# Mixture-attention heads: where the weighted sum over experts is made, and where the masks stand in TensorE's order

## The chip, the cores and the metric

The kernel runs on one Trainium2 chip with eight NeuronCores. All eight run the same program. Core c works on sequence c // 2 of the four and writes 128 of its 256 rows; there is no exchange between cores, so each pair computes the layers of one sequence twice and splits only what can be split by rows. A core has TensorE (matmuls, PE in the profile), VectorE (DVE), ScalarE (ACT), GpSimd (POOL) and a queue for DMAs that is issued from SyncE (SP). SBUF is the working memory, PSUM the memory into which matmuls write: eight banks of 2 KB in each of 128 partitions.

The metric is the device time of the slowest core, in microseconds (us).

## The reference, cut to what matters

The network is six residual blocks: a state-space layer, a rotary cross attention, a low-rank mixture, an attention whose heads have six experts each, a feature attention, and a mixture of 32 experts with two shared ones. The change is in the fourth:

```
H, D, R, S, K = 8, 32, 6, 2, 2          # heads, width, experts of a head, always-on experts, chosen experts
DV = 2 * D
q, k, v = x @ Wq, x @ Wk, x @ Wv        # v: [b, t, H, DV]
rw = ...                                # [R, b, t, H]: 2 experts always on, 2 of the other 4 by a top-2, else 0
mask = (rw != 0)
qe, ke, ve = (q, k through each expert's D x D matrix; v as it is), each times mask
attn = softmax(qe ke^T / sqrt(D))       # for every expert r and head h
o = sum over r of rw[r] * (attn[r] @ ve[r])
y = (o * silu(x @ Wg)) @ Wo
```

So for each of the 8 heads there are 6 attentions of 128 own queries against 256 keys, and their 6 outputs of 64 columns are weighted by rw and divided by the softmax's sum. The six outputs and the six sums lie side by side in one PSUM bank: 6 x (64 + 1) = 390 of 512 columns.

## The kernel before, in words

Every engine has its own instruction stream, and the streams meet at semaphores. Each producing instruction raises its engine's counter by one; `Keys.step` numbers the steps, `Keys.ready` gives the number to wait for. PSUM banks are handed out in rotation by `Keys.take`: whoever takes a bank waits until the step that freed its last holder. Work of the head stage takes from six banks (STREAM_BANKS), the weighing from the two others (VALUE_BANKS). Within a rotation, the order of the calls is thus the order of the banks.

The head stage (`mom_heads` on each engine) is written out by hand. For head h the steps are:

- masks(h), PE: 4 matmuls bring the key masks into a bank (`mom_masks`, from the tile `kept`, which POOL fills).
- keys(h), DVE (`mom_keys`, line 1729): masks x raw keys; POOL casts the result to bf16 (line 2043).
- max(h), PE: 6 bf16 matmuls of rough scores into 3 banks; DVE takes the maxima (line 1737, 3 reductions of 512 columns).
- turn_max(h), PE: one transpose of the maxima (line 1210); ACT negates them (line 734); 3 small DMAs lay them out as rows (line 468). The same SP queue issues 3 loads of expert weights behind the rows of each head.
- scores(h), PE: 12 matmuls in float32 (24 in the trace); shift(h), PE: 3 matmuls that add the rows; ACT takes the exponentials (line 726, 3 of 512 columns).
- weigh(h), PE: 24 matmuls (48 in the trace) of the exponentials with the values, into the head's bank `("ao", h)`, which is one of the two VALUE_BANKS.
- combine(h), DVE (`mom_combine`): the reciprocal of the six sums (line 1745), times rw (line 1746), times the 6 x 64 outputs (line 1747), and the sum over the six (line 1750) into `AO`.

PE's loop step n runs scores(n), shift(n), max(n + 2), masks(n + 3), for n = 2 the raw keys of heads 6 and 7, weigh(n - 1) and turn_max(n + 2). DVE's loop step n runs the maxima of n + 2, keys(n + 3) and combine(n - 1). Matmuls of an identity tile stand in places as fillers (`keep_warm`); they write into a bank that is overwritten afterwards. WARM_AEM says how many stand ahead of the masks of which head, WARM_AEK of the raw keys, WARM_AM of turn_max. Once six of eight heads are combined, a gate multiplies them (line 1781), PE turns them (line 828), and the last two follow. Lines 809, 828 and 1210 are helpers or single calls that record matmuls of many places; the operands tell them apart: `identb,kept` is masks, `w_fexp` 32x128 scores, `area,onesb` shift, `area` 32x256 bf16 max, `area` 128x65 weigh, `identb` 128x512 fillers, `area,w_mamba` 32x256 raw keys.

Of the kernel before, what the change touches and what calls it, by code (L numbers as in the profile page):

```python
# [15 lines left out]
ALU = mybir.AluOpType  # L16
ACT = mybir.ActivationFunctionType
AX = mybir.AxisListType

CORES = 8  # L20
P = 128
# [32 lines left out]
AH, AD, AR, AS = 8, 32, 6, 2  # L54
AV = 64
VW = AV + 1
# [29 lines left out]
    vector=("231111100001101111220000010111210000111000001100132130000000000000000000011111111111111110111100"  # L86
            "010100101001011111011011"),
# [9 lines left out]
WARM_SHIFT, WARM_AM = 3, {1: 4, 7: 3}  # L97
WARM_AEK = {4: 2, 6: 3}
WARM_AT = {1: 2}
WARM_AEM = {4: 1, 5: 2}  # L100

ANGLES, HALVED = 3, 2

# [82 lines left out]
def build(nc, plan, io, out):  # L186
    with ExitStack() as ctx:
# [43 lines left out]
        def view(s, at, shape, dt=F32):  # L231
            size = words(shape[1:]) // (1 if dt == F32 else 2)
            assert at + size <= AREA[s], (at, shape)
            v = area[s][0:shape[0], at:at + size]
            return shaped(v if dt == F32 else v.bitcast(dt), shape[1:])
# [4 lines left out]
        b = Bufs()  # L240
# [77 lines left out]
        b.ANT = [view(0, 11472 + 64 * k, [AR, P], BF16) for k in range(2)]  # L318
        b.AMX = view(0, 11728, [P, AR])
        b.CO = view(0, 11736, [P, AR])  # L320
        b.TMP = view(0, 11744, [P, AR, AV])
        b.AQO = view(0, 12160, [P, KD, P])
        b.APT = [view(1, 16384 + 1536 * k, [P, RH, ARP, NT, P]) for k in range(2)]
        b.AG = view(1, 19456, [P, AH * AV])
# [473 lines left out]
        def _(pe):  # L798
            K = Keys(plan, did, psum)
# [375 lines left out]
            def mom_masks(h):  # L1175

                ps = take(("aem", h))
                if h == 0:
                    stay_warm(ps, "aem")
                keep_warm(ps, WARM_AEM.get(h, 0))  # L1180
                pe.wait_ge(*K.ready("pool" if h else "vector", ("kept", h)))
                for e in range(ARP):
                    for i in range(NT):
                        last = mm(ps[0:RH * AD, e * T + i * P:e * T + (i + 1) * P],
                                  kept[h % HSLOTS][:, i, RH * e:RH * (e + 1), :].rearrange("p r d -> p (r d)"),
                                  identb[:, :])
                last.then_inc(*K.step("tensor", ("aem", h)))
# [62 lines left out]
            def mom_heads():  # L1250

                mom_masks(1)
                ps = take("ag", VALUE_BANKS)
                pe.wait_ge(*K.ready("pool", "own_turned"))
                mm(ps, b.ATO[:, 0, :], w_ag[:, 0, :], True, False)
                mom_turn_max(0)
                mm(ps, b.ATO[:, 1, :], w_ag[:, 1, :], False, True).then_inc(*K.step("tensor", "ag"))
                mom_masks(2)
                for n in range(AH):
                    mom_scores(n)  # L1260
                    if n == 0:
                        mom_max(1)
                        later = take(("aeq", 2), VALUE_BANKS)
                        keep_warm(later, WARM_SHIFT)
                    mom_shift(n)
                    if n == 0:
                        mom_turn_max(1)
                        mom_masks(3)
                    if n + 2 < AH:
                        mom_max(n + 2)  # L1270
                    if n >= 1 and n + 3 < AH:
                        mom_masks(n + 3)
                    if n == 0:
                        mom_raw_keys(4, 2)
                        mom_queries(4, later)
                    if n == 2:
                        mom_raw_keys(6, 2)
                    if n >= 1:
                        mom_weigh(n - 1)
                    if n + 2 < AH:  # L1280
                        mom_turn_max(n + 2)
                turn_rows("aoF_first", b.AO[:, 0:A_FIRST * P], K.ready("vector", "a_gated_first"))
                mom_weigh(AH - 1)

                pe.wait_ge(*K.ready("scalar", "aoF_first"))
                ps = take("aout", BANKS)
                for k in range(A_FIRST):
                    mm(ps[:, 0:D], b.AYT[:, k, :], w_ao[:, k, :], k == 0, False)
# [51 lines left out]
        def _(dve):  # L1340
            K = Keys(plan, did, psum)

            def chain(instruction, name=None, frees=None):

                instruction.then_inc(*K.step("vector", name, frees))
                dve.wait_ge(*K.last("vector"))
# [395 lines left out]
            def mom_combine(h):  # L1742
                dve.wait_ge(*K.ready("tensor", ("weighed_a", h)))
                ps = shaped(K.bank(("ao", h))[:, 0:AR * VW], (AR, VW))
                chain(nc.vector.reciprocal(b.CO[:, :], ps[:, :, AV]))
                chain(nc.vector.tensor_tensor(b.CO[:, :], b.CO[:, :], b.RWO[:, h, :], ALU.mult))
                chain(nc.vector.tensor_tensor(b.TMP[:, :, :], ps[:, :, 0:AV],
                                              b.CO[:, :].unsqueeze(2).broadcast_to([P, AR, AV]), ALU.mult),
                      frees=("ao", h))
                nc.vector.tensor_reduce(b.AO[:, h * AV:(h + 1) * AV], b.TMP[:, :, :].rearrange("p r c -> p c r"), AX.X,  # L1750
                                        ALU.add).then_inc(*K.step("vector"))

            def mom_heads():
                mom_keys(0)
# [454 lines left out]
```

## Time and profile before

| | |
|---|---|
| time before, median of 3 runs | 261.2 us (259.93 to 262.14) |
| the profiled execution's own time | 260.85 us |
| its span on the slowest core (core 3) | 259.1 us |
| spans of the 8 cores | 254.9 to 259.1 us |
| mean granted TensorE clock of the cores | 0.964 to 0.980 |
| busy on core 3: PE, DVE, ACT, POOL | 230.7 (89%), 178.4 (69%), 100.5 (39%), 69.1 (27%) us |
| chain that ended last: PE, DVE, issue, POOL, ACT, DMA | 72%, 11%, 5%, 5%, 4%, 2% |

The span runs from a core's first instruction to its last; the execution's time has 1.7 us around it. The head stage is the stretch from about 157 us to 201 us of core 3. Busy shares are averages over the whole program and say nothing yet of a stage: DVE is 69% busy over the span but near 100% between 180 and 190 us, where 5 us hold 4.90 us of its work.

Times of rows count from the start of the span of the core that the view names. "x3" is three instructions merged into a row; what stands in square brackets is how long the engine was idle just before, and what ended it.

### The profile page before, as it was taken

Reading aid. Unit: us, or ns where it says so; the run is one execution under the profiler, and the core shown is the slowest. Engines: PE = TensorE matmul, PEld = TensorE weight load, DVE = VectorE, ACT = ScalarE, POOL = GpSimd, SP = SyncE. Lnnn points to the kernel's source line nnn. Section 1 sums busy time; section 2 is a strip of 40 time slices with the busy share of each in tenths; the row PEclk is TensorE's granted clock in tenths of the full one; section 3 lists DMA queues with packets and bytes.
Section 4 is the critical chain, followed back from the end, with each engine's and each line's share of the span. In section 5 each row is a group of like instructions: output and inputs, shape, how many; then the busy total and the mean of one; then the engine's idle time right before and its main releaser. Section 6 shows DMA issues by size and latency. Waiting matters only on the chain.

```text
span 259.1 us, 6144 instructions; the slowest of 8 cores (254.9 to 259.1 us)
## 1 busy us (share of the span) xinstructions
PE 230.7 (89%) x2315; PEld 182.6 (70%) x2315; DVE 178.4 (69%) x504; ACT 100.5 (39%) x235; POOL 69.1 (27%) x116
## 2 busy tenths in 40 slices
PE   6599797789986869799999998989899889999994
PEld 2387585689855557577879664567777479999993
DVE  1488867535579967413687677796978448997786
ACT  2445533233037657388322265554343122222220
POOL 1438963740047000002020333374531000000000
PEclk9869979999999979799999999999999999999999
DMA  6699900000000009100000002766775002870000
GB/s 155 164 292 275 311 21 4 1 0 3 0 0 3 2 29 325 40 4 3 0 3 1 0 4 59 252 242 196 271 270 186 0 0 67 278 266 4 4 0 20
DMA packets 6877, 24.31 MB, mean 94 GB/s; under 512 B 1344, under 2 KB 1600, under 8 KB 6336
## 3 DMA queue, kind: packets, MB, share of 16 engines
q1 hardware_dynamic: 6560, 22.43, 27.2%
q10 hardware_dynamic: 288, 1.49, 2.1%
q8 instruction: 19, 0.31, 0.5%
q14 instruction: 10, 0.08, 0.1%
HBM read 23.70 MB, written 0.13 MB: 92 GB/s over the span
## 4 chain that ended last, share of the span: by engine, by line
PE 72%; DVE 11%; issue 5%; POOL 5%; ACT 4%; DMA 2%; POOLq 0%; ACTq 0%; DVEq 0%
PE psum L809 67%; DVE area L1577 4%; PE psum L828 2%; DMA X<-in_x_dram 2%; DVE area L1737 1%; PE psum L950 1%; DVE H L1869 1%; ACT area L726 1%; POOL area L1960 1%; POOL area L2054 1%; POOL small_work L1906 1%; POOL area L1965 1%; PE psum L1064 1%; DVE area L1432 1%; DVE area L1561 1%
## 5 line engine op out<-in xcount | busy, mean ns | idle before, releaser
L809 PE MATMUL psum<-area 128*64 128x65 f32 (+7 forms) x1248 | 94.7, 265 | 6.5 <-ACT area L588 2.3
L809 PEld LDWEIGHTS psum<-area 128*64 128x64 f32 (+5 forms) x1248 | 78.3, 140 | 21.2 <-issue 5.8
L1906 POOL TENSOR_TENSOR small_work<-small_work,pw 128x1 f32<-128x1 f32 (+1 forms) x16 | 9.2, 577 | 91.5 <-DVE small_work L1352 85.7
L809 PE MATMUL psum<-identb 128*128 128x512 bf16 x69 | 20.8, 424 | 3.8 <-POOL identb L2123 2.0
L1577 DVE TENSOR_REDUCE area<-psum 128x2 f32<-128x512 f32 x32 | 19.9, 675 | 3.6 <-PE psum L809 3.5
L785 ACT ACTIVATE area<-psum 128x128 f32<-128x128 f32 x34 | 9.4, 278 | 33.4 <-PE psum L809 32.3
L636 ACT ACTIVATE area<-psum 128x512 f32<-128x512 f32 x32 | 17.5, 599 | 8.3 <-PE psum L809 8.3
L1869 DVE SCALAR_TENSOR_TENSOR H<-psum,area,H 128x256 f32<-128x256 f32 x32 | 15.5, 484 | 1.2
L809 PE MATMUL psum<-AT,w_mamba 128*128 128x128 f32 x128 | 15.6, 278 | 0.7 <-ACT AT L499 0.7
L1737 DVE TENSOR_REDUCE area<-psum 128x2 f32<-128x512 f32 x24 | 15.0, 681 | 1.7 <-PE psum L809 1.7
L726 ACT ACTIVATE area<-psum 128x512 f32<-128x512 f32 x24 | 12.6, 598 | 9.1 <-PE psum L809 9.1
L809 PEld LDWEIGHTS psum<-AT,w_mamba 128*128 128x128 f32 x128 | 14.8, 192 | 1.5 <-ACT AT L499 1.0
L809 PEld LDWEIGHTS psum<-identb 128*128 128x128 bf16 x69 | 6.7, 106 | 11.7 <-issue 3.2
L809 PE MATMUL psum<-w_mamba,area 128*128 128x256 f32 (+1 forms) x56 | 12.7, 369 | 2.1 <-DVE area L1486 1.5
L809 PEld LDWEIGHTS psum<-AT,w_w_in 128*128 128x128 f32 x80 | 12.9, 247 | 2.0 <-issue 1.5
L588 ACT COPY area<-psum 96x1024 bf16<-96x1024 bf16 x12 | 11.6, 1008 | 6.1 <-PE psum L950 6.1
L1861 DVE SCALAR_TENSOR_TENSOR area<-area,psum 128x128 f32<-128x128 f32 x34 | 9.7, 284 | 5.7 <-ACT area L785 5.4
L809 PE MATMUL psum<-AT,w_w_in 128*128 128x128 f32 (+1 forms) x80 | 13.2, 334 | 0.0
L809 PEld LDWEIGHTS psum<-w_mamba,area 128*128 128x128 f32 x56 | 9.8, 190 | 3.9 <-DVE area L1486 1.8
L1425 DVE SCALAR_TENSOR_TENSOR area<-psum,w_small,area 128x128 f32<-128x128 f32 (+3 forms) x36 | 10.7, 344 | 1.1 <-ACT area L521 0.7
L950 PEld LDWEIGHTS psum<-identb,area 128*96 128x96 bf16 x128 | 8.5, 126 | 3.4 <-issue 2.0
L2054 POOL TENSOR_TENSOR area<-area 128x256 f32<-128x256 f32 x16 | 9.5, 613 | 5.1 <-PE psum L809 5.1
(283 smaller groups left out, 376.3 us busy)
## 6 DMA issues: line engine op xcount, KB each, us to landing
area<-in_experts_dram SPq DMA_DIRECT2D x31, 384.0 KB, 4.6
w_mamba<-in_mamba_dram SPq DMA_DIRECT2D x1, 2816.0 KB, 14.9
w_mamba<-in_mom_dram SPq DMA_DIRECT2D x1, 2440.0 KB, 12.4
w_fexp<-in_fexp_dram SPq DMA_DIRECT2D x1, 2056.0 KB, 22.6
w_w_in<-in_w_in_dram ACTq DMA_DIRECT2D x1, 1288.0 KB, 9.0
w_w_in<-in_experts_dram SPq DMA_DIRECT2D x3, 384.0 KB, 4.6
w_ctx<-in_ctx_dram SPq DMA_DIRECT2D x1, 512.0 KB, 5.1
w_rot<-in_rot_dram SPq DMA_DIRECT2D x1, 512.0 KB, 15.8
```

Source lines behind the costliest of these rows:

```text
L588: nc.scalar.copy(t, shaped(K.bank(name).bitcast(BF16), (XG, P))[0:XROWS, :, :]).then_inc(*K.step("scalar", name, frees=name))
L636: nc.scalar.activation(slot_of(i, p).rearrange("p k e t -> p (k e t)"), K.bank(("xt", i, p)), ACT.Exp, scale=XD ** -0.5).then_inc(*K.step( ...
L726: nc.scalar.activation(b.APT[h % 2][:, g, :, :, :].rearrange("p e k t -> p (e k t)"), K.bank(("at", h, g)), ACT.Exp, scale=AD ** -0.5).the ...
L809: return nc.tensor.matmul(out, lhsT, rhs, start=first, stop=last)
L950: last = nc.tensor.transpose(ps[0:XROWS, own_of(h)], src[:, g * XG + h, :], identb[:, :])
L1425: nc.vector.scalar_tensor_tensor(out=x, in0=ps[:, at + begin:at + P], scalar=cw[:, c, TAPS - 1 - n:TAPS - n], in1=x, op0=ALU.mult, op1=ALU ...
L1577: nc.vector.tensor_reduce(b.MX[:, i, h:h + 2], shaped(K.bank(("xs", i, g, p)), (2, T)), AX.X, ALU.max).then_inc(*K.step("vector", ("x_max" ...
L1737: nc.vector.tensor_reduce(b.AMX[:, ARP * g:ARP * (g + 1)], shaped(K.bank(("as", h, g)), (ARP, T)), AX.X, ALU.max).then_inc(*K.step("vector ...
L1861: chain(nc.vector.scalar_tensor_tensor(out=b.EHH[at][:, :], in0=b.ETH[n % 3][:, :], scalar=1.0, in1=ps[:, 0:P], op0=ALU.add, op1=ALU.mult))
L1869: nc.vector.scalar_tensor_tensor(out=b.XO, in0=K.bank(("expert_down", n))[:, 0:D], scalar=share, in1=b.XO, op0=ALU.mult, op1=ALU.add).then ...
L1906: nc.gpsimd.tensor_tensor(out, base, pw[:, 0:out.shape[-1]], ALU.pow).then_inc(*K.step("pool", name))
L2054: nc.gpsimd.tensor_tensor(b.VM[h % 2][:, k, :, 0:AV], b.AV[:, k, h, 0:AV].unsqueeze(1).broadcast_to([P, AR - AS, AV]), b.MK[:, k, h, AS:AR ...
```

## The change

Three things are edited.

1. `mom_combine` works in the head's PSUM bank. The reciprocal goes into 6 free columns of the bank (390 to 395) and no longer into the SBUF tile `CO`; the product with rw reads them there; the product with the 6 x 64 outputs is written over its own input; and the sum over the six reads the bank, with a step of 65 columns, where before it read the SBUF tile `TMP` with a step of 64. `TMP` goes away. The bank becomes free at the sum, no longer at the product.
2. In PE's loop masks(n + 3) stands behind weigh(n - 1), no longer ahead of it (and of the raw keys at n = 2). It concerns n = 1 to 4.
3. The fillers ahead of the masks of heads 4 and 5 (1 and 2 matmuls) are gone.

```
-WARM_AEM = {4: 1, 5: 2}
+WARM_AEM = {}
...
-        b.TMP = view(0, 11744, [P, AR, AV])
...
                     if n + 2 < AH:
                         mom_max(n + 2)
-                    if n >= 1 and n + 3 < AH:
-                        mom_masks(n + 3)
                     if n == 0:
                         mom_raw_keys(4, 2)
                         mom_queries(4, later)
...
                     if n >= 1:
                         mom_weigh(n - 1)
+                    if n >= 1 and n + 3 < AH:
+                        mom_masks(n + 3)
                     if n + 2 < AH:
                         mom_turn_max(n + 2)
...
                 ps = shaped(K.bank(("ao", h))[:, 0:AR * VW], (AR, VW))
-                chain(nc.vector.reciprocal(b.CO[:, :], ps[:, :, AV]))
-                chain(nc.vector.tensor_tensor(b.CO[:, :], b.CO[:, :], b.RWO[:, h, :], ALU.mult))
-                chain(nc.vector.tensor_tensor(b.TMP[:, :, :], ps[:, :, 0:AV],
-                                              b.CO[:, :].unsqueeze(2).broadcast_to([P, AR, AV]), ALU.mult),
-                      frees=("ao", h))
-                nc.vector.tensor_reduce(b.AO[:, h * AV:(h + 1) * AV], b.TMP[:, :, :].rearrange("p r c -> p c r"), AX.X,
-                                        ALU.add).then_inc(*K.step("vector"))
+                inverse = K.bank(("ao", h))[:, AR * VW:AR * (VW + 1)]
+                chain(nc.vector.reciprocal(inverse, ps[:, :, AV]))
+                chain(nc.vector.tensor_tensor(b.CO[:, :], inverse, b.RWO[:, h, :], ALU.mult))
+                chain(nc.vector.tensor_tensor(ps[:, :, 0:AV], ps[:, :, 0:AV],
+                                              b.CO[:, :].unsqueeze(2).broadcast_to([P, AR, AV]), ALU.mult))
+                nc.vector.tensor_reduce(b.AO[:, h * AV:(h + 1) * AV], ps[:, :, 0:AV].rearrange("p r c -> p c r"), AX.X,
+                                        ALU.add).then_inc(*K.step("vector", frees=("ao", h)))
```

PE's order at loop step n = 2, before: from the scores of head 2 to the transpose of the maxima of head 4.

```order
L809 MATMUL psum<-w_fexp 128x128 x12
L809 MATMUL psum<-area,onesb 128x512 x3
L809 MATMUL psum<-area 128x256 x6
L809 MATMUL psum<-identb 128x512 x2
L809 MATMUL psum<-identb,kept 96x128 x4
L809 MATMUL psum<-identb 128x512 x3
L809 MATMUL psum<-area,w_mamba 96x256 x4
L809 MATMUL psum<-area 64x65 x24
L1210 MATMUL psum<-ident,area 6x128
```

The same loop step now:

```order
L808 MATMUL psum<-w_fexp 128x128 x12
L808 MATMUL psum<-area,onesb 128x512 x3
L808 MATMUL psum<-area 128x256 x6
L808 MATMUL psum<-identb 128x512 x3
L808 MATMUL psum<-area,w_mamba 96x256 x4
L808 MATMUL psum<-area 64x65 x24
L808 MATMUL psum<-identb,kept 96x128 x4
L1209 MATMUL psum<-ident,area 6x128
```

The two fillers are gone, the masks stand behind the 24 matmuls of the weighing, and the bank that the masks used to take is now taken by the raw keys of head 6.

DVE's order at the same loop step, before: maxima, keys, the four instructions of the combining, and the next maxima.

```order
L1737 TENSOR_REDUCE area<-psum 128x2 x3
L1729 TENSOR_TENSOR w_fexp<-psum,area 96x512
L1745 RECIPROCAL area<-psum 128x6
L1746 TENSOR_TENSOR area<-area 128x6
L1747 TENSOR_TENSOR area<-psum,area 128x384
L1750 TENSOR_REDUCE area<-area 128x64
```

And now:

```order
L1736 TENSOR_REDUCE area<-psum 128x2 x3
L1728 TENSOR_TENSOR w_fexp<-psum,area 96x512
L1745 RECIPROCAL psum<-psum 128x6
L1746 TENSOR_TENSOR area<-psum,area 128x6
L1747 TENSOR_TENSOR psum<-psum,area 128x6x64
L1749 TENSOR_REDUCE area<-psum 128x64
```

Nothing moved on DVE; all four instructions of the combining touch the bank, and none has two inputs in SBUF any more.

## Rows read from the trace of the kernel before

**Rows 1.** Chain in order of time, core 3: start us, us, what.

```profile
188.63 1.89 DVE area L1737 x3
```

**Rows 2.** Timeline of PE, core 3: start us, us, what, idle before and its end.

```profile
168.57 0.39 PE L809 MATMUL psum<-identb 128*128 128x512 bf16 x1 [0.45 <-ACT area L726]
...
169.11 1.62 PE L809 MATMUL psum<-area 128*64 128x65 f32 x48
170.66 0.27 PE L1210 MATMUL psum<-ident,area 128*6 128x128 f32 x1
...
172.92 0.60 PE L809 MATMUL psum<-identb 128*128 128x512 bf16 x2 [0.46 <-ACT area L726]
...
173.99 0.81 PE L809 MATMUL psum<-identb 128*128 128x512 bf16 x3 [0.24 <-ACT area L726]
174.73 1.11 PE L809 MATMUL psum<-area,w_mamba 32*96 32x256 f32 x8
175.76 1.62 PE L809 MATMUL psum<-area 128*64 128x65 f32 x48
177.31 0.27 PE L1210 MATMUL psum<-ident,area 128*6 128x128 f32 x1
...
186.02 0.27 PE L1210 MATMUL psum<-ident,area 128*6 128x128 f32 x1 [0.29 <-DVE area L1737]
...
187.44 1.97 PE L809 MATMUL psum<-area 32*128 32x256 bf16 x54
...
190.56 0.27 PE L1210 MATMUL psum<-ident,area 128*6 128x128 f32 x1 [0.40 <-DVE area L1737]
```

**Rows 3.** Timeline of DVE, core 3, heads 3 to 7.

```profile
168.21 1.89 DVE L1737 TENSOR_REDUCE area<-psum 128x2 f32<-128x512 f32 x3 [1.01 <-PE psum L809]
...
177.43 0.20 DVE L1745 RECIPROCAL area<-psum 128x6 f32<-128x6 f32 x1 [2.23 <-PE psum L809]
...
179.47 1.87 DVE L1737 TENSOR_REDUCE area<-psum 128x2 f32<-128x512 f32 x3
...
181.86 0.18 DVE L1745 RECIPROCAL area<-psum 128x6 f32<-128x6 f32 x1
...
184.00 1.88 DVE L1737 TENSOR_REDUCE area<-psum 128x2 f32<-128x512 f32 x3
...
188.63 1.88 DVE L1737 TENSOR_REDUCE area<-psum 128x2 f32<-128x512 f32 x3
```

**Rows 4.** The combining's four lines, core 3: duration ns min/median/max, first and last start.

```profile
L1745 DVE RECIPROCAL area<-psum x8: 182/196/197, 170.8 to 198.8; 128x6 f32<-128x6 f32 x8
L1746 DVE TENSOR_TENSOR area<-area x8: 166/376/615, 171.1 to 199.0; 128x6 f32<-128x6 f32 x8
L1747 DVE TENSOR_TENSOR area<-psum,area x8: 557/557/558, 171.4 to 199.2; 128x384 f32<-128x384 f32 x8
L1750 DVE TENSOR_REDUCE area<-area x8: 805/822/861, 172.0 to 199.8; 128x64 f32<-128x384 f32 x8
```

**Rows 5.** Groups of DVE by form, core 3: count, busy us, mean ns of one, idle before.

```profile
L1737 DVE TENSOR_REDUCE area<-psum 128x2 f32<-128x512 f32 x24 | 15.0, 681 | 1.7 <-PE psum L809 1.7
L1781 DVE TENSOR_TENSOR area<-area 128x384 f32<-128x384 f32 x1 | 0.6, 557 | 0.0
```

**Rows 6.** Timeline of ACT, core 3: the exponentials of head 2.

```profile
172.27 1.57 ACT L726 ACTIVATE area<-psum 128x512 f32<-128x512 f32 x3 [1.03 <-PE psum L809]
```

**Rows 7.** Timeline of POOL, core 3.

```profile
186.54 0.61 POOL L2043 CAST area<-w_fexp 96x512 bf16<-96x512 f32 x1 [2.33 <-DVE w_fexp L1729]
```

**Rows 8.** An earlier stage of core 3: timeline of PE.

```profile
105.08 1.55 PE L809 MATMUL psum<-area 128*32 128x128 f32 x31 [1.45 <-issue]
```

**Rows 9.** Windows, core 3: us, busy PE, PEld, DVE, ACT, POOL, PEclk, DMA share, GB/s.

```profile
106.00:111.00 5.00, 5.00 (x67) 3.54 (x67) 1.84 (x4) 2.15 (x4) 0.00 (x0) 0.66 0.01 3
```

**Rows 10.** Timeline of PE, core 0: transpose of head 7's maxima, and its shift.

```profile
187.78 0.27 PE L1210 MATMUL psum<-ident,area 128*6 128x128 f32 x1 [0.31 <-DVE area L1737]
...
192.68 0.39 PE L809 MATMUL psum<-area,onesb 1*128 1x512 bf16 x3 [0.66 <-DMA area<-area]
```

## The prediction, on record before the changed kernel ran

> **What bounds the kernel now.** The page first: PE is 89% busy and 72% of the chain, DVE 11% of the chain. That names no stage, so I read the chain in order of time through the head stage. There it leaves PE: the maxima of DVE stand in it [rows 1], and PE's transposes wait for them at 186.02 and 190.56 [rows 2]. The two timelines show a hand-over. At loop steps 1 and 2 **PE** is the bound. It waits twice for exponentials that free a bank (0.45 us ahead of the masks of head 4, 0.46 us ahead of those of head 5), once more ahead of the raw keys (0.24 us), and DVE idles 2.23 us for it until 177.43 [rows 2, 3]. From 177.43 to 190.5 **DVE** is the bound: maxima, keys and combining follow one another without a gap, one head in 4.53 and 4.63 us (179.47, 184.00, 188.63) [rows 3]. After the last maxima, from the transpose at 190.56 on, PE paces again with scores and weighings. So PE time saved at steps 1 and 2 counts until DVE takes over, and DVE time saved counts for the three combinings up to the last maxima, and for the last one at the end, which PE awaits.
>
> **What the combining costs now.** From start to start it takes 179.47 - 177.43 = 2.04 us, then 184.00 - 181.86 = 2.14; maxima and keys take 181.86 - 179.47 = 2.39, so the third is 4.63 - 2.39 = 2.24 [rows 3]. Three of its four lines are steady; line 1746, six elements, takes 0.17 to 0.61 us [rows 4]. Its long instance, which starts at about 186.6, lies beside a POOL cast of 0.61 us from 186.54 [rows 7]. The Trainium skill (SBUF — State Buffer, "Who interferes with whom") has a VectorE instruction with two SBUF inputs wait for GpSimd instructions that read SBUF; the trace agrees.
>
> **Edit 1, term by term.**
>
> - Reciprocal, now written to PSUM: 0.20 us as before [rows 4].
> - Product with rw: one input in PSUM. I take 0.19, between the free minimum of line 1746 (0.17) and the reciprocal, which also reads six columns of a bank (0.20) [rows 4]. Saved: nothing where POOL is idle, 0.3 to 0.4 where it was in the way.
> - Product with the outputs, in place. Nothing in this trace has DVE write to PSUM. Lower bound 0.557: line 1781 takes that with all operands in SBUF, line 1747 with one in PSUM [rows 4, 5], so the memory has not mattered. Upper bound: reading and writing one bank take turns, 384 more accesses at 1.02 ns (681 ns for 512 columns, less the 0.16 that six elements take [rows 4, 5]), 0.95 us. I take 0.56, the nearer row.
> - The sum, now from PSUM with a step of 65 columns. From SBUF with a step of 64 it takes 0.82 [rows 4]; in-order maxima from PSUM run at 1.02 ns per element, so 384 would take 0.39 + 0.16 = 0.55 [rows 5]. The 0.27 between is the price of the order. Bounds: 0.55, if a bank doesn't charge it; 1.09, if it charges it twice. I take 0.82, since the instruction, shape and order are line 1750's and only the memory changes, which cost line 1747 nothing.
>
> The Trainium skill (PSUM — Partial Sum Buffer, "Specifications") says that any non-contiguous pattern slows matmuls markedly, with 8-byte lines, where SBUF (SBUF — State Buffer, the note on cachelines) has 16-byte ones and charges for each new line. By that rule the sum keeps at least its surcharge; by in-order rows alone it would lose it, which is the first rival.
>
> New combining, start to start: 0.23 + 0.22 + 0.59 + 0.74 = **1.78 us** (durations plus the gaps of 0.03; the next maxima start 0.08 before the sum ends). The bank is freed one instruction later, at no cost: weigh(h) takes the bank of head h - 2, whose combining is over a period earlier.
>
> **Edits 2 and 3, walked through.**
>
> Step 1: PE's idle 0.45 us, the filler (0.22) and the masks (0.54 - 0.22 = 0.32) no longer stand ahead of weigh(0), which has all it needs and starts at 168.1 instead of 169.11 [rows 2]. Weighing takes 1.55 to the next instruction, masks 0.32: 170.0. Then the transpose at 170.66 wants the maxima of head 3, done at 168.21 + 1.89 = 170.10 [rows 3]. So it goes at 170.15: **0.51 us** earlier; DVE cuts off the rest.
>
> Step 2: the bank that the masks of head 5 waited for now goes to the raw keys, and those two banks come free with the first two exponentials. The exponentials run from 172.27 [rows 6], now 171.76, so PE waits once, from 171.9 to 172.85. Three fillers (174.73 - 173.99 = 0.74) are left ahead of the raw keys (175.76 - 174.73 = 1.03); then weighing 1.55, masks 0.32 [rows 2]: 172.85 + 0.74 + 1.03 + 1.55 + 0.32 = 176.5, against 177.31. **0.8 us** earlier on PE. But keys(5) on DVE stood on masks that came early, and DVE then idled; now they come at 176.5, keys take 0.6, and combine(1), queued behind them, starts at 177.2 instead of 177.43. The move passes only **0.23 us** to DVE: that wait takes most of what PE gained. POOL's cast of these keys ends at 177.9, just as PE wants it. Steps 3 and 4: the masks are done 0.4 to 0.6 us before DVE asks; no cost.
>
> DVE chain from 177.2: 178.98, + 2.39, + 1.78 = 183.15 (was 184.00), + 2.39 + 1.78 = 187.3 (was 188.63). PE has the rough scores ready: from one transpose (186.02) to the last of them (187.44) 1.4 us [rows 2], so for the last maxima by 186.6. Sum: 0.23 of the move, then 2.04 - 1.78 = 0.26, 0.36, 0.46 of the three combinings: **1.3 us** at the transpose of 190.56. Behind it PE's order is unchanged. The last combining meets no POOL work, so it stays within 0.02 us. POOL's own work and ACT's have slack throughout.
>
> **Sum:** -1.3 us on the profiled execution, 260.85 to 259.55. The median is 0.35 above it, so I forecast 261.2 - 1.3 = **259.9 us**. All cores have the same stage, so the slowest gains like the rest.
>
> **The rivals.**
>
> A. *The bank takes the strided sum at its in-order rate* (0.55). For: PSUM and SBUF are charged alike in order, and the surcharge may be SBUF's alone. Against: it is a price of the order in the only row that has it [rows 4]. Three combinings give 0.8 more, less 0.1 for rough scores that come too late, the last one 0.27: -2.3, **258.9 us**. Chance 0.28.
>
> B. *Working in the bank is dear*: product 0.95, sum 1.09, 0.66 us more per combining at four places in series: -1.3 + 2.6 = +1.3, **262.5 us**, slower than before. Break-even is 0.33 us more per combining. For: no row has DVE write to PSUM. Against: PSUM reads cost nothing extra. Chance 0.10.
>
> C. *The clock falls.* The longest wait of PE in the stage grows to 0.95 us at 171.9, and three fillers are gone. Earlier, TensorE stood idle 1.45 us until 105.08 [rows 8], and the stretch behind it was granted 0.66 of full speed over 5 us, part of it at 1.2 GHz [rows 9]: 0.34 x 5 = 1.7 us lost at most. Against: 0.95 is shorter, work lies on both sides. -1.3 + 1.7: **261.6 us**. Chance 0.08.
>
> D. *Rows come late.* On core 0 the shift of head 7 comes 192.68 - 187.78 = 4.9 us after its transpose, the last 0.66 of it waiting for the small DMAs [rows 10]; core 3 needs no such wait. Heads that follow faster push those rows against the expert loads issued in the same queue. It takes 0.7 to 1.3: **260.5 us**. Chance 0.14.
>
> My forecast keeps 0.40.
>
> **How the numbers follow.** A measurement of this kernel tells about 1%, 2.6 us: its three runs spread by 2.2. The forecast, C and D lie inside it, and so do A (-2.3) and B (+1.3) at their centre. Below 258.6 falls a third of A and little of the rest, and what my walk misses: faster 0.15. Above 263.8 only B together with C: slower 0.05. Same 0.80. The range takes in A and most of B and 0.4 us of scatter at either end: 258.5 to 262.2.
>
> **What would show it.** Line 1749 at 0.82 (0.55 is A, above 1 is B); line 1747 at 0.56; line 1746 at 0.19 beside POOL work; PE's 0.45 us wait gone at step 1, one wait of about 0.95 at step 2; keys(5) on DVE now waiting for PE's masks; maxima of heads 6 and 7 following at 4.2 us; granted clock 1.00 through the stage; shift of head 7 waiting for DMA or not. The forecast is wrong if DVE's period doesn't shrink, or if the last transpose of maxima moves by much less or more than 1.3 us.

## The result, and the profile after

| | before | after |
|---|---|---|
| median of 20 runs each, same chip, taken in turns | 260.96 us | 262.66 us |
| ratio, 95% interval | | 1.0073 [1.0047, 1.0099] |
| profiled execution, its span on the slowest core | 260.85, 259.1 us | 264.14, 262.4 us |
| spans of the 8 cores | 254.9 to 259.1 us | 254.5 to 262.4 us |
| head stage, mean of 8 cores | 44.50 us | 46.56 us |
| head stage, lowest to highest core | 44.1 to 45.0 us | 42.5 to 50.5 us |

The kernel became **1.9 us slower** (0.0073 x 261), where 1.3 us faster was forecast; 262.66 also lies above the range. Ratios leave out executions in which all cores of one die ran some per cent longer at a lower clock, medians keep them, and since the profiled execution of e8_fill_loads2 is of this kind (cores 2 and 3), its stage below is the mean of the six other cores.

"Head stage" is, here and below, the time from the transpose of head 0's maxima to the last transpose of the combined outputs, read from TensorE's timeline of each core. Before, all cores need about the same. After, core 2 is the fastest and core 5 the slowest (view of the cores: span and mean granted clock):

```profile
core 2: 254.5 us, clock 0.965
...
core 5: 262.4 us, clock 0.954
```

The combining did what it was meant to do, and more. The four lines on core 5, which answer to [rows 4]:

```profile
L1745 DVE RECIPROCAL psum<-psum x8: 189/192/204, 167.7 to 202.3; 128x6 f32<-128x6 f32 x8
L1746 DVE TENSOR_TENSOR area<-psum,area x8: 164/164/166, 168.0 to 202.5; 128x6 f32<-128x6 f32 x8
L1747 DVE TENSOR_TENSOR psum<-psum,area x8: 567/567/567, 168.2 to 202.7; 128x384 f32<-128x384 f32 x8
L1749 DVE TENSOR_REDUCE area<-psum x8: 558/558/559, 168.8 to 203.3; 128x64 f32<-128x384 f32 x8
```

The sum fell from 822 to 558 ns, the six-element product from a median of 376 to 164 ns, and the large product rose by only 10 ns. On a core where nothing else went wrong this shows. TensorE on core 2, loop steps 2 and 3 (start, duration, what, idle before; to be held against [rows 2]):

```profile
167.37 0.27 PE L1209 MATMUL psum<-ident,area 128*6 128x128 f32 x1 [0.22 <-DVE area L1736]
...
170.26 0.81 PE L808 MATMUL psum<-identb 128*128 128x512 bf16 x3 [1.00 <-ACT area L725]
171.00 1.10 PE L808 MATMUL psum<-area,w_mamba 32*96 32x256 f32 x8
172.03 1.62 PE L808 MATMUL psum<-area 128*64 128x65 f32 x48
...
173.84 0.27 PE L1209 MATMUL psum<-ident,area 128*6 128x128 f32 x1
...
178.23 0.27 PE L1209 MATMUL psum<-ident,area 128*6 128x128 f32 x1 [0.33 <-DVE area L1736]
...
182.16 0.27 PE L1209 MATMUL psum<-ident,area 128*6 128x128 f32 x1 [0.19 <-DVE area L1736]
```

From transpose to transpose it takes 6.47, 4.39 and 3.93 us, where it was 6.65, 4.18 and 4.53; over the stage core 2 needs 42.48 us, 2.0 less than the mean before. Only one core of eight ran so. The same places on core 5, the slowest:

```profile
167.26 0.27 PE L1209 MATMUL psum<-ident,area 128*6 128x128 f32 x1 [0.22 <-DVE area L1736]
...
169.21 0.39 PE L808 MATMUL psum<-area,onesb 1*128 1x512 bf16 x3 [0.55 <-DMA area<-area]
...
170.86 1.44 PE L808 MATMUL psum<-identb 128*128 128x512 bf16 x3 [1.04 <-ACT area L725]
172.23 2.02 PE L808 MATMUL psum<-area,w_mamba 32*96 32x256 f32 x8
174.18 2.87 PE L808 MATMUL psum<-area 128*64 128x65 f32 x48
176.98 0.66 PE L808 MATMUL psum<-identb,kept 128*96 128x128 bf16 x4
177.44 0.40 PE L1209 MATMUL psum<-ident,area 128*6 128x128 f32 x1
...
193.12 1.17 PE L808 MATMUL psum<-w_fexp 32*128 32x128 f32 x24
196.75 0.39 PE L808 MATMUL psum<-area,onesb 1*128 1x512 bf16 x3 [2.46 <-DMA area<-area]
```

Two things stand there. **First**, after the wait of 1.04 us every matmul takes 1.6 to 1.8 times as long as on core 2: fillers 1.44 for 0.81, raw keys 2.02 for 1.10, weighing 2.87 for 1.62, masks 0.66 for 0.42. These four differences make 3.0 us, and the step takes 10.18 us instead of 6.47 (0.55 of it the wait at 169.21). The granted clock says the same, in the view of windows (after the times and the length: busy us and count of PE, PEld, DVE, ACT and POOL, then mean clock, DMA share, GB/s), core 5 first and core 2 second:

```profile
168.00:180.00 12.00, 10.32 (x138) 6.69 (x136) 5.30 (x12) 3.73 (x8) 6.14 (x10) 0.72 0.62 199
...
168.00:180.00 12.00, 10.50 (x216) 7.79 (x211) 8.81 (x20) 4.91 (x11) 8.21 (x14) 1.00 0.83 267
```

0.72 over 12 us is 3.4 us at full rate lost; part of the stretch ran at 1.2 GHz, the lower of the two levels. Before, no core's clock fell in this stage. After, it fell at this step on **six of eight** (0, 3, 4, 5, 6, 7), at 168.7 to 171.6 us, and their step took 9.2 to 10.4 us; it took 6.43 and 6.47 on cores 1 and 2. Of the two longest, 10.18 and 10.39 us on cores 5 and 7, 0.55 and 1.13 us are waits for rows of head 2. **Second**, the rows of heads 6 and 7 come late: 2.46 us on core 5, 0.96 to 1.63 on five others, where it was at most 0.86 on four cores before ([rows 10] is one of them). Behind such a wait core 5 falls to half clock a second time (198.2 us), and core 1, spared at step 2, for the first (190.0 us). SP's queue on core 5 shows what those rows stand behind:

```profile
188.22 1.40 SPq L453 DMA_DIRECT2D area<-in_experts_dram  x3
190.42 2.16 SPq L467 DMA_DIRECT2D area<-area  x3
192.63 1.39 SPq L453 DMA_DIRECT2D w_w_in<-in_experts_dram  x3
```

The rows of head 7 (three small DMAs, issued from 190.42 on) go out 2.2 us after three expert loads of 384 KB in the same queue, and are waited for until 196.75. The chain of the page shows the new waits as DMA, 2% before:

```profile
PE 73%; DVE 9%; DMA 5%; issue 4%; ACT 4%; POOL 3%; SPq 1%; POOLq 0%; ACTq 0%; DVEq 0%
```

Against before, core 5's stage is 6.3 us longer (50.5 for 44.1): about +3.7 in the step with the half clock (0.55 of it rows of head 2), +3.0 and +1.2 around the rows of head 7, -1.6 for what the change gained.

### The profile page after: what moved, and what is told of

Read it like the earlier page. It is cut to its first block, busy times and chain, and to the rows that moved or that the text cites. A ratio compares the mean times of both kernels' runs of the same rounds, so it can differ in the third digit from the quotient of the medians.

```text
span 262.4 us, 6140 instructions; the slowest of 8 cores (254.5 to 262.4 us)
## 1 busy us (share of the span) xinstructions
PE 233.3 (89%) x2312; PEld 184.7 (70%) x2312; DVE 174.7 (67%) x504; ACT 100.6 (38%) x235; POOL 69.2 (26%) x116
## 4 chain that ended last, share of the span: by engine, by line
PE 73%; DVE 9%; DMA 5%; issue 4%; ACT 4%; POOL 3%; SPq 1%; POOLq 0%; ACTq 0%; DVEq 0%
PE psum L808 68%; DVE area L1576 4%; DMA area<-area 3%; PE psum L827 2%; PE psum L949 1%; DMA X<-in_x_dram 1%; DVE H L1868 1%; POOL area L1959 1%; SPq L467 1%; POOL small_work L1905 1%; POOL area L1964 1%; DVE area L1431 1%; DVE area L1560 1%; PE psum L1063 1%; ACT AT L498 0%
## 5 line engine op out<-in xcount | busy, mean ns | idle before, releaser
L808 PE MATMUL psum<-area 128*64 128x65 f32 (+7 forms) x1248 | 95.8, 270 | 6.1 <-ACT area L587 2.3
L808 PEld LDWEIGHTS psum<-area 128*64 128x64 f32 (+5 forms) x1248 | 79.8, 146 | 21.3 <-issue 5.9
L949 PE MATMUL psum<-identb,area 128*96 128x128 bf16 x128 | 9.2, 224 | 1.9 <-POOL area L1993 1.1
```

The costliest lines, as they stand in the source:

```text
L808: return nc.tensor.matmul(out, lhsT, rhs, start=first, stop=last)
L949: last = nc.tensor.transpose(ps[0:XROWS, own_of(h)], src[:, g * XG + h, :], identb[:, :])
```

## The experiments

The theory after the result: the combining gains; the wait of 1.0 us that edits 2 and 3 leave in one piece lets the clock fall; and heads that follow faster run into the expert loads. Rivals: the move of the masks is dear in itself, or the in-bank combining disturbs the others. Each ratio is against the kernel before on the same chip (its medians: 261.15, 260.98 and 262.37 us for the three chips). "Falls" counts cores whose clock fell at loop step 2; cores 1 and 5 of after and cores 1 and 3 of e2_order (183.3 and 183.7 us) also fell later. "Rows" are the waits for rows of heads 5 to 7.

| kernel | edits 1, 2, 3 | beside them | ratio [95%] | stage, mean | falls | rows, us |
|---|---|---|---|---|---|---|
| before | | | 1 | 44.50 | 0 | 0.3 to 0.9 on 4 cores |
| after | 1, 2, 3 | | 1.0073 [1.0047, 1.0099] | 46.56 | 6 | 0.4 to 2.5 on 6 |
| e1_bank | 1 | | 0.9983 [0.9933, 1.0034] | 44.04 | 0 | 0.4 to 1.3 on 5 |
| e2_order | 2, 3 | | 1.0121 [1.0054, 1.0188] | 47.09 | 6 | 0.4 to 0.8 on 3 |
| e9_order_warm | 2 | | 1.0101 [1.0068, 1.0135] | 46.39 | 3 | 0.4 to 0.9 on 6 |
| e10_no_warm | 3 | | 1.0061 [1.0021, 1.0102] | 44.84 | 1 | 0.3 to 1.1 on 5 |
| e3_fill | 1, 2, 3 | fillers in the wait | 0.9955 [0.9911, 0.9998] | 43.85 | 0 | 0.2 to 1.0 on 7 |
| e4_loads | 1, 2, 3 | loads of head 6 later | 0.9995 [0.9955, 1.0035] | 45.60 | 7 | 0.2 to 0.6 on 3 |
| e5_fill_loads | 1, 2, 3 | both | 0.9988 [0.9954, 1.0022] | 43.34 | 1 | none |
| e8_fill_loads2 | 1, 2, 3 | fillers; loads of heads 5, 6 later | 0.9881 [0.9814, 0.9949] | 43.61 of 6 cores (42.3 to 42.4 on 3) | 1 | none |
| e11_bank_loads2 | 1 | loads of heads 5, 6 later | 0.9904 [0.9864, 0.9944] | 43.03 | 0 | none |
| e12_before_loads2 | | loads of heads 5, 6 later | 0.9983 [0.9955, 1.0011] | 44.11 | 0 | none |
| e13_bank_spread | 1 | loads spread | 0.9949 [0.9915, 0.9984] | 43.26 | 0 | none |
| e14_fill_spread | 1, 2, 3 | fillers; loads spread | 0.9906 [0.9871, 0.9940] | 42.41 | 0 | none |

**The edits one by one.** e1_bank is the kernel before with edit 1, the new `mom_combine`:

```
-                chain(nc.vector.tensor_tensor(b.TMP[:, :, :], ps[:, :, 0:AV],
+                chain(nc.vector.tensor_tensor(ps[:, :, 0:AV], ps[:, :, 0:AV],
```

> The kernel before with edit 1 alone (scaling and sum in the head's bank); masks and fillers stand as before. Clock theory (the slowdown comes from TensorE's longer wait at loop step 2, after which its clock falls to half on six of eight cores): no new wait here, so no stretch at half clock near the raw keys of head 6, combining 1.5 us in place of 2.0 to 2.2, and 259.5 us against 261.0 of before, less what late rows of head 7 take. Rival (work in the bank itself is what costs, by holding banks or disturbing PE): no faster than before, 261 to 263 us.

Measured: 0.9983 [0.9933, 1.0034], no clock falls, the mean stage 0.5 us shorter. In-bank combining disturbs nobody. On core 4 the DVE timeline shows what limits the gain:

```profile
172.96 0.20 DVE L1745 RECIPROCAL psum<-psum 128x6 f32<-128x6 f32 x1 [2.39 <-PE psum L808]
...
174.75 1.89 DVE L1736 TENSOR_REDUCE area<-psum 128x2 f32<-128x512 f32 x3 [0.19 <-PE psum L808]
...
178.91 1.89 DVE L1736 TENSOR_REDUCE area<-psum 128x2 f32<-128x512 f32 x3 [0.18 <-PE psum L808]
```

With the short combining DVE waits for PE ahead of each maxima, and heads follow at 4.17 us, not at 3.9: PE's own masks, which wait 0.45 us for an exponential in each step, have become the bound. Late rows came on top, up to 1.25 us on five cores. And there is a third kind of wait, which no core had before. TensorE on core 4, which had no late rows:

```profile
175.10 0.42 PE L808 MATMUL psum<-identb,kept 128*96 128x128 bf16 x4 [0.45 <-ACT area L725]
...
187.97 1.04 PE L808 MATMUL psum<-area 128*64 128x65 f32 x29 [0.53 <-issue]
```

The second row stands in the middle of the 48 matmuls of a weighing: TensorE stood still for 0.53 us with no semaphore to wait for, and for as long again at 193.61. Such waits, called issue waits below, of 0.2 to 1.1 us stand in the stage on one to four cores of the nine other kernels, after among them, and on no core of before, e2_order, e9_order_warm, e11_bank_loads2 and e12_before_loads2. What causes them is open.

e2_order is edits 2 and 3 with the old combining.

```
-WARM_AEM = {4: 1, 5: 2}
+WARM_AEM = {}
...
+                    if n >= 1 and n + 3 < AH:
+                        mom_masks(n + 3)
```

> The kernel before with edits 2 and 3 alone (masks behind the weighing, their fillers gone); the combining works in SBUF as before. Clock theory: most cores show the clock at half speed for some us at loop step 2, with two to four us more between the transposes of the maxima of heads 3 and 4 than without it, and the time is 262.5 to 264.5 us, since edit 1's gain is missing. Rival (the bank is what costs): 259.5 to 261 us, as the walk of the prediction has it for the moved masks.

Measured: 1.0121 [1.0054, 1.0188], the highest ratio of all, though from four executions and with an interval that overlaps those of after and e9_order_warm. TensorE on core 1 shows the wait and the half clock without any in-bank work:

```profile
169.64 1.44 PE L809 MATMUL psum<-identb 128*128 128x512 bf16 x3 [1.00 <-ACT area L726]
171.00 2.02 PE L809 MATMUL psum<-area,w_mamba 32*96 32x256 f32 x8
172.96 2.87 PE L809 MATMUL psum<-area 128*64 128x65 f32 x48
```

So the fall belongs to the order, not to the bank. There is a second, smaller price: on core 2, whose clock did not fall, the stage is still 44.39 us against 44.12 to 44.26 on undelayed cores before. The masks that come late cost a DVE that has a long combining to do behind them (the step from head 4 to head 5 takes 5.06 us, was 4.18).

e9_order_warm keeps the fillers (`WARM_AEM = {4: 1, 5: 2}`) and moves only the masks; e10_no_warm has the old order and only takes the fillers away (`WARM_AEM = {}`).

> The kernel before with the masks moved behind the weighing and their fillers kept (1 and 2, right ahead of the masks). If the wait of step 2 is what the clock answers to (one wait of 1.0 us where there were two of 0.46 and 0.24 with work between), the half clock appears here as well on most cores, and the time is 262 to 264 us. If the missing fillers are the cause, the clock stays at full speed and the time is 260.5 to 261.5 us.

> The kernel before with edit 3 alone: the three fillers ahead of the masks of heads 4 and 5 gone, the masks in their old place. If the number of fillers decides over the clock, several cores show half clock at step 2 and the time is 261.5 to 263; if the one long wait that the new order makes decides, the clock stays at full speed and the time is that of before, within 0.5 us.

Measured: 1.0101 [1.0068, 1.0135] and 1.0061 [1.0021, 1.0102]. Moving the masks alone leaves a wait of 0.88 us and gives falls on three cores, where it was expected on most; on cores without a fall the step from head 4 to 5 is 5.07 us, as in e2_order. TensorE on core 2 of e9_order_warm:

```profile
171.78 1.17 PE L809 MATMUL psum<-identb 128*128 128x512 bf16 x3 [0.88 <-ACT area L726]
172.88 2.02 PE L809 MATMUL psum<-area,w_mamba 32*96 32x256 f32 x8
```

Taking the fillers away alone leaves seven of eight cores at 43.9 to 45.2 us. The eighth fell, and was the slowest of its execution. TensorE on core 7 of e10_no_warm:

```profile
169.59 0.39 PE L809 MATMUL psum<-area,onesb 1*128 1x512 bf16 x3 [0.29 <-DMA area<-area]
...
170.66 0.42 PE L809 MATMUL psum<-identb,kept 128*96 128x128 bf16 x4 [0.46 <-ACT area L726]
...
171.73 1.23 PE L809 MATMUL psum<-identb 128*128 128x512 bf16 x3 [0.65 <-ACT area L726]
172.89 2.02 PE L809 MATMUL psum<-area,w_mamba 32*96 32x256 f32 x8
```

Three shorter waits of 1.4 us together, the first one for late rows, were followed by the same fall. The two waits that stand there on all cores (0.45 and 0.65 us) left the clock at full speed on the seven others, though together they are longer than the one of 1.00 us. So the loss from taking the fillers away alone (neither of the two expected outcomes) came in the profile from a single core, and the metric is set by such a core.

**The wait filled.** e3_fill is the kernel after with four fillers in the wait of loop step 2. They write into the bank that the weighing takes next, which is free already, so they wait for nothing:

```
                     if n == 2:
+                        early = take(("ao", n - 1), VALUE_BANKS)
+                        keep_warm(early, 4)
                         mom_raw_keys(6, 2)
                     if n >= 1:
-                        mom_weigh(n - 1)
+                        mom_weigh(n - 1, early)
```

> The changed kernel with 4 fillers into the weighing's bank, which are issued while PE waits at step 2 for the exponentials (0.88 us of the wait of about 1.0); nothing is later by it. Clock theory: clock at full speed through step 2 on all cores, transpose of head 4's maxima about 6.5 us after that of head 3, time 2 to 3 us less than the changed kernel: 259.5 to 260.7. Row theory (the rows of head 7 arrive late behind the expert loads, whatever the clock): 262 or more, the wait ahead of head 7's shift grows by what was won.

Measured: 0.9955 [0.9911, 0.9998]: the loss of the change has become a small gain. TensorE on core 5, and under it that core's window as for the kernel after:

```profile
166.73 1.88 PE L808 MATMUL psum<-identb 128*128 128x512 bf16 x7
168.54 1.10 PE L808 MATMUL psum<-area,w_mamba 32*96 32x256 f32 x8
...
171.38 0.27 PE L1209 MATMUL psum<-ident,area 128*6 128x128 f32 x1
```

```profile
168.00:180.00 12.00, 11.29 (x237) 8.57 (x235) 8.92 (x19) 4.89 (x11) 6.86 (x11) 1.00 0.69 225
```

The wait is gone, and the step takes 6.42 us where it took 10.18. The four fillers cost nothing (6.42 to 6.47 us with and without them on cores that keep their clock and have no late rows), and the granted clock is 1.00. No core fell. The mean granted clock over all cores and all executions that count in the ratios shows that this is not one profile's luck: on this chip it is 0.972 before, 0.971 in e1_bank, 0.963 in e2_order, 0.967 in e4_loads (next) and 0.974 in e3_fill. What stays are late rows: 0.97 and 0.42 us on core 4, up to 0.98 on six others.

**The rows moved out of the way.** e4_loads is the kernel after with the expert loads that stood behind the rows of head 6 issued behind those of head 7.

```
+                if h == AH - 2:
+                    continue
-                for n in range(SLOTS * h // AH, SLOTS * (h + 1) // AH):
+                for n in range(SLOTS * (h - (h == AH - 1)) // AH, SLOTS * (h + 1) // AH):
                     load_expert(n)
```

> The changed kernel with the three expert loads of head 6 issued behind the rows of head 7, no longer ahead of them. Row theory: the DMA wait ahead of head 7's shift, 0 to 2.5 us on the cores of the changed kernel, goes to zero, and the time falls by 1 to 1.5 us to about 261.3. Clock theory: the stretch at half clock at step 2 stays on most cores, so the time stays above that of before (261.0).

Measured: 0.9995 [0.9955, 1.0035], 0.8% better than the kernel after, although the clock fell on seven cores. On core 0 the shift of head 7 no longer waits for its rows:

```profile
192.56 1.17 PE L810 MATMUL psum<-w_fexp 32*128 32x128 f32 x24
193.55 0.39 PE L810 MATMUL psum<-area,onesb 1*128 1x512 bf16 x3
```

So late rows were the second part of the loss: moving them out of the way gave back 0.8%, filling the wait 1.2%. e5_fill_loads joins both edits.

> The changed kernel with both: 4 fillers in the wait of step 2, and the loads of head 6 behind the rows of head 7. Clock and row theory together: no half clock at step 2, no DMA wait ahead of the shift of head 7 (about 5.9 us from the last transpose of maxima to the first of the gated rows), the stage about 1.5 us shorter than with the fillers alone (43.9 us on average, 42.3 expected), time 258.5 to 260. Rival (the rows are only moved: a wait returns at the shift of head 6, or the time is set elsewhere): no better than the fillers alone.

Measured: 0.9988 [0.9954, 1.0022]; the sum of both gains was expected and did not come. Its profile has a mean stage of 43.34 us, better than e3_fill, but two cores that wait for rows of head 2, and one of them fell although the fillers were there. TensorE on core 3:

```profile
170.40 0.39 PE L810 MATMUL psum<-area,onesb 1*128 1x512 bf16 x3 [0.74 <-DMA area<-area]
...
170.95 2.85 PE L810 MATMUL psum<-identb 128*128 128x512 bf16 x7
```

Moving head 6's loads does not touch the rows of head 2, so this explains one core of one execution, not why the kernel is no better than e3_fill. Four of its cores also have issue waits, 0.79 us together on core 7. Over the executions that count in the ratios, the mean span of a core is 1.4 us shorter than before in both kernels, but the slowest core is 0.3 us faster in e5_fill_loads and 1.6 us in e3_fill. The rest stays open. Two more ways to place the loads were tried. In e8_fill_loads2 the loads of heads 5 and 6 both wait for the rows of head 7; e11_bank_loads2 has this with edit 1 alone, e12_before_loads2 has it alone:

```
+                if 5 <= h < AH - 1:
+                    continue
-                for n in range(SLOTS * h // AH, SLOTS * (h + 1) // AH):
+                for n in range(SLOTS * (5 if h == AH - 1 else h) // AH, SLOTS * (h + 1) // AH):
```

> As the kernel with fillers and moved loads, but the loads of heads 5 and 6 both stand behind the rows of head 7. Row theory: the waits ahead of the shift of head 6 (up to 1 us on single cores) go too, stage 42.3 us on all cores, 258.5 to 259.5 us. Rival: the last expert weights come too late for the last stage, which then waits for DMA; slower than with the loads of head 6 alone moved.

> The kernel before with edit 1 alone and the expert loads of heads 5 and 6 behind the rows of head 7. Row theory: edit 1 alone gained 1.9 us up to the last transpose of maxima and lost about 0.9 of it (on average over cores) to late rows; without that loss the stage takes 42.9 us, and the time is 259.2 to 260 us. Rival (edit 1 is worth nothing for the end): 261 us, as with edit 1 alone.

> The kernel before, whose only change is that the expert loads of heads 5 and 6 stand behind the rows of head 7. It shows how much of the gain with edit 1 and moved loads is the loads' own. Row theory: before, four of eight cores waited 0.3 to 0.9 us for the rows of head 7; these waits go, the stage takes 44.1 us on every core against 44.1 to 45.0, and the time falls by 0.3 to 0.6 us, to 260.5. Rival (the moved loads are the whole gain): 259 us or less.

Measured: 0.9881 [0.9814, 0.9949] (from three executions), 0.9904 [0.9864, 0.9944] and 0.9983 [0.9955, 1.0011]. The loads alone are worth at most half a per cent: without other edits the stage is 44.11 us on every core, which is what undelayed cores had anyway. With edit 1 six cores come to 42.9 us (TensorE on core 1 of e11_bank_loads2: the transpose and the shift of head 7, with no wait between them):

```profile
185.21 0.27 PE L1211 MATMUL psum<-ident,area 128*6 128x128 f32 x1
...
189.28 0.39 PE L810 MATMUL psum<-area,onesb 1*128 1x512 bf16 x3
```

That is 1.2 us less than e12_before_loads2: what edit 1 is worth when its gain reaches the end. 0.97 us of it stand at the last transpose of maxima (32.67 us after the first, for 33.64), not the 1.9 that the expectation took. In e1_bank only 0.5 us of it was left in the mean: late rows of heads 5 to 7 took 0.5 us of it (0.3 before), issue waits 0.2. e8_fill_loads2 had its one fall on core 7, behind 1.39 us for rows of head 2:

```profile
169.64 0.39 PE L810 MATMUL psum<-area,onesb 1*128 1x512 bf16 x3 [1.39 <-DMA area<-area]
...
172.66 2.02 PE L810 MATMUL psum<-area,w_mamba 32*96 32x256 f32 x8
```

To spare head 2 as well, the last two kernels spread the 24 loads as 3, 2, 3, 4, 3, 0, 0, 9 over the eight heads: e13_bank_spread with edit 1 alone, e14_fill_spread with all edits and the fillers.

```
+EXPERTS_BY = (0, 3, 5, 8, 12, 15, 15, 15, 24)
...
-                for n in range(SLOTS * h // AH, SLOTS * (h + 1) // AH):
+                for n in range(EXPERTS_BY[h], EXPERTS_BY[h + 1]):
```

> Edit 1 alone, and the 24 expert loads spread as 3, 2, 3, 4, 3, 0, 0, 9 over the rows of heads 0 to 7 (before: 3 behind each). Row theory: the waits of 0.3 to 0.5 us ahead of the shift of head 2, which single cores showed with edit 1 and the loads of heads 5 and 6 moved, go as well, stage 42.9 us on all cores; time as there or up to 0.3 us less, 258.4 to 258.9. Rival: four loads behind head 3 make the rows of head 4 late, and it is slower than that kernel.

> The whole change (all three edits), with 4 fillers in the wait of step 2 and the loads spread as 3, 2, 3, 4, 3, 0, 0, 9. Clock and row theory: with neither half clock nor late rows the stage takes 42.3 us on every core, 0.6 us less than with edit 1 alone, time 257.8 to 258.6. Rival (the moved masks are worth nothing even so, or the clock falls on single cores when the rows of head 2 are late): no faster than edit 1 alone with the same loads.

Measured: 0.9949 [0.9915, 0.9984] and 0.9906 [0.9871, 0.9940]. e14_fill_spread has no fall and no late row, and seven cores need 42.3 to 42.4 us. TensorE on core 5, the eighth, which needs 43.2 us and has an issue wait of 0.39 us later:

```profile
167.57 1.88 PE L809 MATMUL psum<-identb 128*128 128x512 bf16 x7
169.38 1.11 PE L809 MATMUL psum<-area,w_mamba 32*96 32x256 f32 x8
```

e13_bank_spread was expected to be as fast as e11_bank_loads2 or a little faster; it came out slower, but the two intervals overlap. Three of its cores have a longer step between heads 4 and 7, and two of them an issue wait there; TensorE on core 2:

```profile
184.91 0.83 PE L809 MATMUL psum<-w_fexp 32*128 32x128 f32 x16 [1.11 <-issue]
```

The ratios of e14_fill_spread, e11_bank_loads2 and e8_fill_loads2 can't be told apart; all three beat both kernels. Edits 2 and 3, once the wait is filled, are worth 0.6 us in the stage of undelayed cores (42.3 for 42.9), which the ratios do not resolve. e11_bank_loads2 does it with the fewest edits and neither a moved mask nor a wait to fill.

## Why the prediction was wrong, step by step

**The walk itself held, with two terms mis-sized.** On core 2, without a fall or a late row, the last transpose of maxima came 1.54 us earlier after the first (33.64 us before, 32.10 now), against 1.3 forecast. Two errors of opposite sign make this:

- *The sum, "I take 0.82".* It measured 0.558, so rival A's size was the right one. The Trainium skill (PSUM — Partial Sum Buffer, "Specifications") gives a charge for non-contiguous patterns to matmuls; carried over to VectorE's read it spoke for 0.82, and the measurement decides against that reading. With the six-element product at 0.164 (forecast 0.19) and the large one at 0.567 (0.56), a combining takes 1.50 us from start to start, 0.5 to 0.7 less than before.
- *"The move passes only 0.23 us to DVE."* It passed less than nothing. Relative to head 2's transpose, that of head 3 came 0.42 us earlier (forecast 0.51), that of head 4 0.60 (forecast 0.8), but the combining behind the late masks began 0.87 us after head 4's transpose and no longer 0.12. That is 0.15 us later than before. Another 0.2 us of what the three combinings saved was lost at head 7's transpose, which PE now reaches after the maxima and no longer before. DVE on core 2 (174.71 against the transpose at 173.84, shown above):

```profile
174.10 0.69 DVE L1728 TENSOR_TENSOR w_fexp<-psum,area 96x512 f32<-96x512 f32 x1 [2.88 <-ACT area L718]
174.71 0.19 DVE L1745 RECIPROCAL psum<-psum 128x6 f32<-128x6 f32 x1
...
176.21 1.88 DVE L1736 TENSOR_REDUCE area<-psum 128x2 f32<-128x512 f32 x3
```

- *"Line 1746 at 0.19 beside POOL work".* Right: 164 to 166 ns in all eight instances. With one input in PSUM the product no longer has two in SBUF, and the trace agrees with the rule of the Trainium skill that the prediction named (SBUF — State Buffer, "Who interferes with whom").
- *"One wait of about 0.95 at step 2".* Right: 1.00 and 1.04 us.

**The step that failed: "The clock falls ... 1.7 us lost at most ... chance 0.08".** The mechanism, the place and the wait were named, and then set aside because "0.95 is shorter, work lies on both sides". It was the likeliest case: six of eight cores. And it costs 2.7 to 3.2 us on a core (9.2 to 10.4 us for 6.45, less the waits for rows of head 2), not 1.7. The price came from one stretch that lost 1.7 us of clock [rows 9]; here each of the six cores lost 3.4 us of it, over the fillers, the raw keys, the weighing and the masks, all of them on the path. The chance and the price together were an expected 0.1 us, where the step shows about 3 us on each of six cores. e3_fill shows that the fall is the cause of this part: filling the wait alone moved the ratio from 1.0073 to 0.9955.

**The second step that failed: rival D, "rows come late ... 0.7 to 1.3 ... chance 0.14".** Its mechanism is right as well. Six cores waited, up to 2.46 us, and on two of them half clock followed. e4_loads shows it as a cause of its own: 1.0073 to 0.9995. The Trainium skill (DMA: Bandwidth & Descriptors, "Queues, rings and completion order") says that SP has one row of rings, and that each DMA engine consumes its ring in order: small rows behind 384 KB loads have to let them pass. The trace agrees: with no loads ahead of them (e11, e12, e13, e14) no core waits for the rows of head 7.

**And the frame was wrong.** C and D were treated as rare cases next to the forecast, each taken alone and for "the slowest core" as if one core stood for all. The metric is the slowest of eight. A mishap that strikes each core with some chance strikes the metric nearly always, and both struck together on core 5. The two rivals that end above the time before, B and C, had 0.18 together, too little for that reason. (Slower, in the prediction's own terms, meant above 263.8 us, and 262.66 lies below that. Nor did its range take in "most of B": B's own sum, 262.5, lies above its end at 262.2.)

**What stays open.** Why the same wait of 1.0 us is followed by a fall on most cores and not on others (cores 1 and 2 of after, core 7 of e4_loads, cores 0 and 2 of e2_order). Why e5_fill_loads is no faster than e3_fill. What the issue waits are: the page of the profile lists a DMA queue of instructions beside the loads, but no run tests whether the two get in each other's way. And whether the cheap sum is due to PSUM or to the step of 65 in place of 64, since the two changed together.

## What to carry to other kernels

Before an edit takes fillers away or joins two short waits of TensorE into one, price all that follows at half clock, for any one of the cores, and look for a bank that is free anyway to fill the wait into: that cost nothing here. When a stage gets faster, look at what else is timed by its pace: in e1_bank the cores waited 0.5 us in the mean for small transfers that stood in one queue behind large ones, of 1.2 us that edit 1 can gain, until the large ones were issued later.

## What the runs showed of the hardware

- VectorE's sum over a step of 65 columns in PSUM takes 558 ns for 384 elements (1.45 ns each). The same sum over a step of 64 in SBUF takes 798 to 868 ns on the eight cores before (2.1 to 2.3 ns each). An elementwise product that reads and writes the same bank takes 567 ns, against 557 into SBUF.
- Waits of TensorE of 0.88 to 1.04 us were followed by half clock on 3 to 7 of eight cores, while the pair of 0.46 and 0.24 us with fillers between [rows 2] never was, and a pair of 0.45 and 0.65 us (e10_no_warm) only on the core with 0.29 us of late rows ahead of it. The only falls of e5_fill_loads, e8_fill_loads2 and e10_no_warm came behind a wait for rows of head 2 (0.74, 1.39 and 0.29 us), but such a wait of 0.70 us on core 5 of e10_no_warm had none behind it. The Trainium skill (TensorE: Matmul & The Clock Gate, "Part 1") has the gate set by how busy TensorE has been recently; the trace agrees in this, that what filled the wait also held the clock at 1.00.
- Half clock, once it began at step 2, made matmuls 1.6 to 1.8 times as long. Where it took 3.4 us of clock the step was 2.7 to 3.2 us longer, waits for rows left out; where it took 1.7 (core 7 of e2_order, core 5 of e9_order_warm) it was 1.6 to 1.9 us longer.
- TensorE stood still for up to 1.11 us in the middle of a run of matmuls with no semaphore to wait for (core 2 of e13_bank_spread).
